# A decoder layer on one core: the order of the work on all five engines is replaced

## The diff under test

Every engine gets a new sequence of calls, in the opening part, in `body` and in the closing part; the banks that are named one by one in the closing part change with it. No helper is changed, so the work itself stays the same. The core of the diff, engine by engine:

```diff
# PE, body and opening
             def body(i):
                 self_scores(i, 0, 2)
                 if i > 1:
-                    cross_rows(i - 2, 31, 32)
                     heads_to_rows("cross", i - 2, 0)
-                self_scores(i, 2, 4)
+                q_T(i + 1)
+                cross_rows(i - 1, 0, 1)
+                self_scores(i, 2, 3)
+                cross_rows(i - 1, 1, 2)
+                self_scores(i, 3, 4)
+                cross_rows(i - 1, 2, 3)
                 if i > 1:
                     cross_max_T(i - 2, 1)
-                cross_rows(i - 1, 0, 3)
-                self_scores(i, 4, 6)
+                cross_rows(i - 1, 3, 4)
+                self_scores(i, 4, 5)
+                cross_rows(i - 1, 4, 5)
+                self_scores(i, 5, 6)
                 self_values(i, 0)
-                self_scores(i, 6, 7)
-                cross_rows(i - 1, 3, 5)
-                self_scores(i, 7, 8)
+                self_scores(i, 6, 8)
                 k_T(i + 1)
+                cross_rows(i - 1, 5, 7)
                 cross_scores(i - 2, 1, 0, 1)
...
                 cross_scores(i - 1, 0, 8, 9)
-                cross_rows(i - 1, 24, 26)
+                cross_rows(i - 1, 24, 25)
                 cross_scores(i - 1, 0, 9, 10)
+                rows_to_T("cross", i - 2)
+                cross_rows(i - 1, 25, 26)
+                self_max_T(i + 1)
+                cross_rows(i - 1, 26, 27)
+                cross_scores(i - 1, 0, 10, 11)
+                cross_rows(i - 1, 27, 28)
+                cross_scores(i - 1, 0, 11, 12)
+                cross_o(i - 2)
+                cross_rows(i - 1, 28, 31)
+                cross_values(i - 1, 0)
+                cross_rows(i - 1, 31, 32)
                 if i < NP - 2:
                     x_T(i + 2)
-                cross_scores(i - 1, 0, 10, 11)
-                self_max_T(i + 1)
-                cross_rows(i - 1, 26, 28)
-                cross_scores(i - 1, 0, 11, 12)
-                cross_rows(i - 1, 28, 29)
-                if i < NP - 2:
-                    q_T(i + 2)
-                cross_rows(i - 1, 29, 30)
-                cross_values(i - 1, 0)
-                cross_rows(i - 1, 30, 31)
 
             x_T(0)
             q_T(0)
             v_rows(0)
             k_T(0)
+            kv(0, 1)
             kv(0, 0)
-            kv(0, 1)
+            self_rows(0, 0, 3)
             x_T(1)
-            self_rows(0, 0, 8)
+            self_rows(0, 3, 8)
             self_max_T(0)
             k_T(1)
             q_T(1)
-            self_scores(0, 0, 6)
+            self_scores(0, 0, 8)
             self_values(0, 0)
-            self_scores(0, 6, 8)
             self_values(0, 1)
             heads_to_rows("self", 0, 0)
             heads_to_rows("self", 0, 1)
             rows_to_T("self", 0)
             self_o(0)
+            self_rows(1, 0, 2)
             x1_T(0)
+            self_rows(1, 2, 4)
             qx_T(0)
-            self_rows(1, 0, 8)
+            self_rows(1, 4, 8)
+            v_rows(1)
             self_max_T(1)
-            v_rows(1)
             x_T(2)
-            q_T(2)
             for i in range(1, NP - 1):
                 body(i)
-            cross_rows(5, 31, 32)
             heads_to_rows("cross", 5, 0)
             cross_max_T(5, 1)
-            self_scores(7, 0, 4, sc[0], sc[1], mx[1], ot)
# PE, last part
-            hidden(3, 2, mx[2])
-            hidden(3, 3, pj[0])
+            hidden(3, 3, sc[0])
             output(2, 3)
-            hidden(3, 4, sc[1])
             output(2, 4)
+            result_rows(1, sc[1], mx[0])
+            hidden(3, 4, mx[1])
             output(2, 5)
             output(2, 6)
-            hidden(3, 5, sc[0])
-            result_rows(1, ot, mx[1])
             output(2, 7)
-            hidden(3, 6, mx[2])
-            output(3, 0, mx[0], pj[1])
+            hidden(3, 5, mx[2])
+            hidden(3, 6, sc[1])
+            output(3, 0, mx[0], ot)
+            hidden(3, 7, sc[0])
             output(3, 1)
-            hidden(3, 7, ot)
+            result_rows(2, pj[0], pj[1])
             output(3, 2)
-            result_rows(2, mx[1], pj[0])
             output(3, 3)
             output(3, 4)
             output(3, 5)
             output(3, 6)
             output(3, 7)
-            result_rows(3, sc[1], pj[0])
+            result_rows(3, mx[1], pj[1])
# SP (DMA issue)
-                    send_self_maxima(i, 0)
-                    send_self_maxima(i, 1)
                     send_cross_maxima(i - 2, 1, 0)
                     send_cross_maxima(i - 2, 1, 1)
                 send_parts("q", i + 1, 0)
                 send_parts("q", i + 1, 1)
                 send_parts("q", i + 1, 2)
+                send_parts("k", i + 1, 2)
+                send_parts("k", i + 1, 1)
                 send_parts("k", i + 1, 0)
-                send_parts("k", i + 1, 1)
-                send_parts("k", i + 1, 2)
+                if i > 1:
+                    load_ctx(i, 1)
+                send_cross_maxima(i - 1, 0, 0)
                 send_cross_maxima(i - 1, 0, 1)
-                send_cross_maxima(i - 1, 0, 0)
                 load_ctx(i + 1, 0)
                 send_parts("qx", i, 0)
+                send_parts("kx", i, 0)
                 send_parts("qx", i, 1)
-                send_parts("qx", i, 2)
-                send_parts("kx", i, 0)
                 send_parts("kx", i, 1)
+                send_self_maxima(i + 1, 0)
                 send_parts("kx", i, 2)
-                load_ctx(i + 1, 1)
+                send_self_maxima(i + 1, 1)
                 if i < NP - 2:
                     load_x(i + 3)
+                send_parts("qx", i, 2)
 
             load_x(0)
+            weights(cwq_sb, cwqT, attn_weights_in)
             load(ident_sb, ident, ident_in)
+            weights(wkv_sb, wkv, wkv_in)
             weights(wq_sb, wq, wq_in)
-            weights(wkv_sb, wkv, wkv_in)
+            load_x(1)
             load(mask_f, mask, mask_in)
-            weights(cwkv_sb, cwkvT, cwkv_in)
             load_ctx(0, 0)
             load_ctx(0, 1)
             load(coef_in, coefs, coefs_in)
-            load_x(1)
             send_parts("q", 0, 0)
+            weights(cwkv_sb, cwkvT, cwkv_in)
             send_parts("q", 0, 1)
             send_parts("q", 0, 2)
             send_parts("k", 0, 0)
+            send_parts("k", 0, 2)
             send_parts("k", 0, 1)
-            send_parts("k", 0, 2)
-            weights(cwo_sb, cwoT, attn_weights_in)
-            weights(cwq_sb, cwqT, attn_weights_in)
+            weights(w1_sb, w1, ffn_weights_in)
             weights(wo_sb, wo, attn_weights_in)
-            send_parts("kx", 0, 0)
-            send_parts("kx", 0, 1)
-            send_parts("kx", 0, 2)
             send_self_maxima(0, 0)
             send_self_maxima(0, 1)
+            send_parts("k", 1, 1)
+            send_parts("kx", 0, 2)
+            send_parts("q", 1, 2)
+            send_parts("k", 1, 2)
             send_parts("q", 1, 0)
             send_parts("q", 1, 1)
-            send_parts("q", 1, 2)
             send_parts("k", 1, 0)
-            send_parts("k", 1, 1)
-            send_parts("k", 1, 2)
-            load_ctx(1, 0)
-            weights(w1_sb, w1, ffn_weights_in)
+            send_parts("kx", 0, 1)
+            send_parts("kx", 0, 0)
+            load_x(2)
+            weights(cwo_sb, cwoT, attn_weights_in)
             load_ctx(1, 1)
-            load_x(2)
             send_parts("qx", 0, 0)
             send_parts("qx", 0, 1)
# ACT, body
 
             def body(i):
-                self_exps(i, 0, 4)
+                self_exps(i, 2, 4)
+                high("q", i + 1)
                 if i > 1:
                     cross_max_high(i - 2, 1)
                 self_exps(i, 4, 6)
                 copy_out("self", i, 0)
                 self_exps(i, 6, 8)
                 high("k", i + 1)
+                cross_exps(i - 2, 1, 0, 1)
                 copy_out("self", i, 1)
-                cross_exps(i - 2, 1, 0, 3)
+                cross_exps(i - 2, 1, 1, 3)
                 copy_v(i + 1)
                 copy_T(oT_s, "self_t2", i)
                 cross_exps(i - 2, 1, 3, 9)
@@ -1060,22 +1071,20 @@
                 copy_kv(i, 0)
                 copy_T(x1T, "x1T", i)
                 cross_max_high(i - 1, 0)
+                high("qx", i)
                 copy_out("cross", i - 2, 1)
-                high("qx", i)
+                cross_exps(i - 1, 0, 0, 2)
                 copy_kv(i, 1)
-                cross_exps(i - 1, 0, 0, 2)
+                cross_exps(i - 1, 0, 2, 4)
                 copy_vx(i - 1, 1)
-                cross_exps(i - 1, 0, 2, 3)
+                cross_exps(i - 1, 0, 4, 10)
                 copy_T(oT_x, "cross_t2", i - 2)
-                cross_exps(i - 1, 0, 3, 10)
+                self_max_high(i + 1)
+                cross_exps(i - 1, 0, 10, 12)
+                copy_out("cross", i - 1, 0)
                 if i < NP - 2:
```

(225 more changed lines are left out.)

531 lines of the change are left out of this document (223 added, 308 removed).

## The computation

```python
x = x + attn(layernorm(x), Wq, Wkv, Wo)                  # causal, 16 heads
x = x + xattn(layernorm(x), ctx, Wq, Wk, Wv, Wo)         # 16 query heads, 4 key/value heads
x = x + ffn(layernorm(x), ...)
# ffn:
hidden = x @ W1 + b1
imag = w_imag * sin(theta + hidden * 0.1)
phase = cos(theta) * w_real + sin(theta) * w_imag
return relu(hidden + phase * imag * 0.1) @ W2 + b2
```

## Baseline

| | us |
|---|---|
| median of 3 runs | 469.94 (466.55 to 471.78) |
| profiled execution, time | 472.03 |
| profiled execution, span | 470.3 |
| PE busy | 417.4 (89%), mean granted clock 0.965 |
| DVE busy | 307.9 (65%) |
| ACT busy | 245.9 (52%) |
| POOL busy | 96.5 (21%) |
| DMA queue q1, share of 16 DMA engines | 37.2% |

### One profiled run, no edit

How to read it: one execution, slowest core, us unless ns; L and a number is a source line. 1 busy time by engine, 2 the same in 40 slices (tenths; PEclk the granted TensorE clock), 3 DMA queues, 4 the chain that set the end, 5 groups by cost and what they waited for, 6 DMA issues and landing times.

```text
span 470.3 us, 8482 instructions
## 1 busy us (share of the span) xinstructions
PE 417.4 (89%) x3080; PEld 280.9 (60%) x3080; DVE 307.9 (65%) x737; ACT 245.9 (52%) x576; POOL 96.5 (21%) x148
## 2 busy tenths in 40 slices
PE   3628458997999999999999999999899999999992
PEld 3327356755867767766776686666545655655551
DVE  1384343795678678777677767877869945765561
ACT  1203403354556565655555666565676668567550
POOL 4452021151113213123113210300600110120022
PEclk9958977999899999999999999999999999999997
DMA  6850873735337165264462824900600000000012
GB/s 190 112 107 2 114 214 108 106 78 108 68 39 177 42 71 114 72 105 89 95 95 55 124 56 53 153 13 11 92 10 1 1 2 18 2 17 0 0 36 70
DMA packets 37573, 33.20 MB, mean 71 GB/s; under 512 B 5588, under 2 KB 37020, under 8 KB 37532
## 3 DMA queue, kind: packets, MB, share of 16 engines
q1 hardware_dynamic: 37532, 32.66, 37.2%
HBM read 11.62 MB, written 1.64 MB: 28 GB/s over the span
## 4 chain that ended last, share of the span: by engine, by line
PE 76%; DVE 6%; DMA 5%; SPq 4%; ACT 3%; issue 2%; POOL 1%; DVEq 0%; POOLq 0%; ACTq 0%
PE pj L256 9%; PE mx L350 7%; PE pj L247 7%; PE ot L413 5%; PE sc L402 5%; PE pj L312 4%; PE mx L460 3%; SPq L821 3%; PE sc L450 3%; DMA kept<-x_dram 3%; PE mx L450 3%; PE sc L373 3%; PE ot L390 2%; PE sc L376 2%; PE pj L460 2%; PE pj L424 2%
## 5 line engine op out<-in xcount | busy, mean ns | idle before, releaser
L1341 DVE TENSOR_REDUCE max_x<-mx 100x1 f32<-100x361 f32 x218 | 107.0, 521 | 22.7 <-PE mx L350 21.6
L999 ACT ACTIVATE p_cross<-sc 128x400 f32<-128x400 f32 (+1 forms) x146 | 69.6, 507 | 24.3 <-PE sc L402 21.4
L350 PE MATMUL mx<-kx_stack,qx_stack 96*100 96x361 bf16 x218 | 60.2, 325 | 0.3
L402 PE MATMUL sc<-qx_stack,kx_stack 98*128 98x400 bf16 (+1 forms) x146 | 47.3, 336 | 2.2 <-ACT p_cross L999 2.0
L1335 DVE TENSOR_REDUCE max_s<-mx 100x4 f32<-100x400 f32 x64 | 33.8, 564 | 5.8 <-PE mx L338 5.1
L1628 POOL TENSOR_SCALAR vareps<-moments 100x2 f32<-100x2 f32 (+1 forms) x20 | 4.5, 225 | 154.4 <-DVE moments L1267 154.4
L350 PEld LDWEIGHTS mx<-kx_stack,qx_stack 96*100 96x100 bf16 x218 | 25.7, 126 | 13.5 <-issue 5.4
L991 ACT ACTIVATE p_self<-sc 100x400 f32<-100x400 f32 x60 | 27.9, 502 | 10.7 <-PE sc L376 10.1
L238 PE MATMUL pj<-ident_sb,xn 100*128 100x100 f32 x60 | 8.8, 274 | 23.4 <-DVE xn L1273 23.4
L335 PE MATMUL mx<-mask_bf,ident_bf 100*100 100x400 bf16 x64 | 23.9, 373 | 4.4 <-DVE max_s L1335 4.4
L460 PE MATMUL mx<-p_self,w_sb 128*128 128x400 f32 x64 | 27.0, 503 | 0.8 <-ACT p_self L1036 0.8
(11 more groups left out here) (255 smaller groups left out, 917.7 us busy)
## 6 DMA issues: line engine op xcount, KB each, us to landing
ctxT_sb<-ctxT_dram SPq DMA_DIRECT2D x16, 361.0 KB, 4.2
q_stack<-q_parts SPq DMA_DIRECT2D x48, 100.0 KB, 3.5
k_stack<-k_parts SPq DMA_DIRECT2D x48, 100.0 KB, 4.4
qx_stack<-qx_parts SPq DMA_DIRECT2D x48, 100.0 KB, 3.9
kx_stack<-kx_parts SPq DMA_DIRECT2D x48, 90.2 KB, 3.9
w_sb<-w_dram SPq DMA_DIRECT2D x2, 1024.0 KB
kept<-x_dram SPq DMA_DIRECT2D x8, 200.0 KB
out_dram<-fin SPq DMA_DIRECT2D x8, 200.0 KB
```

What stands on the lines that cost most here:

```text
L350: nc.tensor.matmul(into[:S, :T], qx_stack[p % 2][:KROWS, h % HT, h // HT, b * S:(b + 1) * S], kx_stack[p % 2][:KROWS, h // R, b, :], start ...
L402: nc.tensor.matmul(into[:TROWS[j], :RS].rearrange("p (r s) -> p r s", r=R), kx_stack[p % 2][:KM, g, b, j * 128:j * 128 + TROWS[j]], qx_sta ...
L999: nc.scalar.activation(p_cross[:rows, n, :], src[:rows, :RS], ACT.Exp, scale=SCALE).then_inc(free, 1)
L1341: nc.vector.reduce_max(max_x[:, b, h % HT, h // HT:h // HT + 1], src[:S, :T], AX.X).then_inc(free, 1)
```

## Timing with the edit

New time over old: 0.9899, so faster.

The changed kernel takes 464.66 us (median of 4 runs, 464.36 to 465.65) against 470.86 us of the kernel before (median of 4 runs, 466.55 to 472.35): a ratio of 0.9899, 95% interval 0.9855 to 0.9943, or 1.0% less. The profiled execution took 465.65 us, its span is 463.9 us.

A forecast was written before the change was run, and what follows sets the result against it. The prediction took TensorE's queue to bound the middle and waits the two ends. From 469.9 us it took 1 (opening), 1 (first pass) and 4 (tail), steady pass unchanged, to 463.9; forecast 464 us, range 455 to 474.

The forecast's parts named there:

- The steady pass gains nothing: Middle of the kernel: TensorE is busy 39.64 of 40 us, no matrix product changes, so a few tenths per pass at most.
- the tail gives 4 us: End of the kernel: both finishes come earlier in VectorE's order, ending a chain of store, GpSimd addition and finish; 4 us off.
- The opening gains 1 us: Start of the kernel: x of pair 2 no longer behind w1, but self_o(0) slips several us for cwo; 1 us gained.
- The first pass gains 1 us: First pass after the opening: the maxima now go out inside the other copies; 1 us gained.
- The other side: Steady passes: later copies make TensorE wait 2 us in each of six, adding 12, 476 us; slower by over 1%: 0.16.
- the sum of 6 us: Whole kernel: gains of 1 us in the opening, 1 in the first pass, 4 in the tail; 469.9 to 463.9 us.

## Looking back

### Why the prediction was right in its total and wrong in its parts

The main cause of the measured outcome, 464.66 us against 470.86, is the closing part: with all else of the change kept and the old closing part put back, the kernel takes 471.05 us, so the whole net gain is gone. More than half of that is one chain. Before, the output buffer was single: GpSimd's addition of kept and b2 for quarter q waited for the stores of quarter q-1, and the finish on VectorE, which stands in line ahead of quarter 3's work, waited for GpSimd. With the old closing part and two such buffers the kernel takes 467.65 us, 3.4 less than with one. The change reaches the same by calling the finishes of quarters 1 and 2 earlier.

- *The steady pass gains nothing, as TensorE is busy for 39.64 of 40 us in it.* Right: four passes take 153.5 us before and 153.6 after.
- *The finishes come earlier in VectorE's order, and the tail gives 4 us.* Right mechanism, size too small: 5.3 us by the traces before and after, 6.4 by the run with the old closing part. The term counted only the way from finish to end. It left out that a VectorE queue held by a finish also delays the sines and relus of quarter 3, and so TensorE's last products. Before one of them TensorE stood 0.8 us in the kernel before, and 2.1 us in the changed one with the old closing part, where the next products also ran at a lower granted clock (0.62) and took 1.8 us more. The rest of the new closing order is worth 1.2 to 3.0 us, depending on what is compared. The 12.5 us from finish(2, 0) to the end did not shrink (13.3 after); they no longer decide the end: the last finish waited 6.5 us for GpSimd before, and now waits 4.6 us for TensorE's result.
- *The opening gains 1 us: x of pair 2 leaves w1's shadow, and cwo comes late and takes most of it back.* This is the step that failed, in sign: by the traces the opening lost 2.9 us. The load of x was on the path as said (asked for first in the kernel before, it gave 3.0 us; VectorE had stood for 3.0 of its 11.39 us), but cwo cost far more: its load was issued at 52.4 us, and TensorE stood 13.3 us before self_o(0). The prediction had "several us". Against the 52.3 us at which self_o(0) ran before, the slip is indeed 6.2 us, to 58.5; but what counts is when it could run in the new order, which is 45.4 us. With cwo's issue moved to right behind wo and nothing else changed, the kernel takes 454.86 us, 9.8 less. Two things the prediction had wrong on the way. It said that self_o(0) needs cwo: it reads wo only, and waits for cwo because the loads of wo, cwq and cwo count on one semaphore; cwo is first read at 148.3 us in the changed kernel. And it counted only the eighteen copies ahead of the load, 11.5 us in all, but SyncE's queue had also stood for 7.2 us ahead of the first of them, until TensorE had read the stack that they overwrite. The Trainium skill, page DMA: Bandwidth & Descriptors, section Rules for kernel authors, has the rule: issue a DMA early and wait on its semaphore late. The traces agree: the same 256 KB waited for over 13.3 us cost no wait where it was issued 30 us earlier.
- *The first pass gains 1 us, as the maxima go out inside the other copies.* Right cause, but put at a quarter of its size: the first pass took 35.0 us instead of 39.1. With this move alone in the kernel before it took 35.55 us. The wait of 2.8 us for the maxima stood in the list of waits of the kernel before, and could have been the term. That kernel's total, though, is not clearly below the kernel before (ratio 0.9944 to 1.0008); in its trace the next four passes ran 1.1 us longer.
- *The other side: copies of q, k and the context that leave later make TensorE wait 2 us per pass.* It did not happen: behind 110 us the changed kernel has 0.7 us of waits for DMA in all. But it was close: with the two copies of the self maxima at their old place and the rest of the new order kept, the kernel takes 474.17 us (median of five executions; a sixth took 480.0), 9.5 more. The trace of the sixth has waits for DMA of up to 1.8 us in the later passes.

So the sum of 6 us was met by luck, because the parts erred in opposite ways: by the traces the opening was put 3.9 us too good, the first pass 3.1 and the closing 1.3 us too bad. What stays open: how the two parts ahead of the closing split their account (with the old closing part they come out 1.3 us slower than the kernel before, while the traces give them 1.1 us of gain), whether the other moves in the closing part made 1.2 or 3.0 us, and how much of the 9.5 us belongs to the two copies themselves rather than to the last part of qx ahead of them.

### What to carry to other kernels

- When an engine's order is planned anew, go through each load once and compare its issue with the moment when the call that waits for it *could* run in the new order, not when it ran in the old one. One misplaced issue cost 9.8 us here, more than the whole change won.
- Look at what a call waits for, not only at what it reads. Where several loads count on one semaphore and a call waits for the full count, it waits for all of them: here a product that reads wo stood 13.3 us for cwo.
- A wait inside an in-order queue can cost twice: what waits, and what stands behind it. Look for a buffer that is written again only after its store has landed, and give it a second copy or move the waiting call behind the work of others.
- Where one engine issues all copies in a row, a copy of 6 KB that releases the next stage should not stand behind copies that nobody waits for yet. In the kernel before, moving two such copies took 3.5 us off the first pass, though not clearly off the whole time.

### What the runs showed of the hardware

- Each of the eighteen stack copies of 90 to 100 KB held SyncE's queue for 0.55 to 0.6 us, so they and the gaps between them were 11.5 us before the next load was even issued. The load of cwo itself took 6.1 us once issued in that traffic.
- A wait on DMA also slowed what came after it. In the changed kernel the granted clock was 0.64 from 40 to 60 us and 0.52 from 58.5 to 63.0, and the eight products behind the 13.3 us of idle time took 3.75 us; with cwo early, where TensorE had stood only 0.63 us before them, the same eight took 1.94 us. The two are nearly what the lower level (1.2 GHz) and the full one (2.4 GHz) give. The Trainium skill, page TensorE: Matmul & The Clock Gate, section What's actually happening, says that throttled is the default and that activity releases it. By that rule a wait in which the clock falls costs more than its length, and the traces agree: 13.3 us of wait and 1.8 us in the products behind it.
- A shorter wait was followed by the lower clock in one kernel and not in another. In the changed kernel with the old closing part, the products behind a wait of 2.05 us ran at a granted clock of 0.62 and took 1.8 us more; in the kernel before, 0.79 us of wait at the same place left the clock at 1.00.
